# A two-layer transformer on eight cores: a new order in three stages, and softmax sums kept by VectorE

## The diff under test

The diff has 1,006 lines; this is its core, with the lines that it takes away left out (they stand in the functions above).

- First norm: the copy to bf16 of the next tile is put ahead of the evictions of v on ScalarE, the identity for the transposes is loaded by itself and the other constants after the third tile, and the v projection goes in 64 units of one tile and one block of columns, the first four tiles block by block. The gate weights come in another layout from the host.
- Attention: the matmul against ones is gone. VectorE adds each exponent tile to one of three f32 accumulators; at the end of a chunk one f32 matmul against ones sums over the partitions, and the results rotate through three banks. ScalarE waits for VectorE before it writes a pT buffer again.
- Shared expert's output: the first block's weights are asked for before the shared expert has ended.
- Sign pre-pass: 256 blocks of 128x1024, eight an expert, with five load buffers and four store buffers.
- Second norm and mix: the rows stay in the core. TensorE transposes the normed and the rounded rows, ScalarE evicts them, and the mix stage works from there in four VectorE operations for each of 16 blocks; TensorE takes each block for the first three groups of k and r as it comes. The transposed reads from memory, both copies there, and the joins 3, 4 and 5 are gone; the scan is written in place.

```diff
+def ln_hi(k, a, i):
+
+    r, b = LNT[i][1], ln_base(i)
+    st2 = k.st2 if i % 2 == 0 else k.st3
+    a.wait_ge(k.ln_v, b + 6)
+    a.activation(st2[0:r], st2[0:r], AF.Sqrt).then_inc(k.ln_a, 1)
+    a.wait_ge(k.ln_v, b + 8)
+    if i >= 2:
+        a.wait_ge(k.tr_hi, i - 1)
+    a.activation(k.xb[i % 2][0:r, :], k.xt[i % 2][0:r, :], AF.Copy).then_inc(k.ln_a, 1)
+
 def ln_act(k, a):
+    ln_hi(k, a, 0)
     for i in range(NLN):
...
+        r, dst = LNT[i][1], ln_fm(k, i)
         for half in range(2):
             a.wait_ge(k.tr_hi, i + 1)
...
 def ln_pe(k, t):
+    t.wait_ge(k.ci_ld, 16)
+    for i in range(NLN):
+        _, r, _, own = LNT[i]
...
     qc, kt, q0, diag = TILES[st]
     c = 3 * h + qc
...
+    if st in CHUNK_START and c >= 3:
...
+def sum_step(k, t, c, g):
+
+    w = QW[c % 3]
+    t.wait_ge(k.at_su, g + 1)
+    if c:
+        t.wait_ge(k.at_rc, c)
+    t.matmul(k.pb[7][0:128, 0:w], k.c_onesf[:], k.acc[c % 3][:, 0:w], start=True, stop=True).then_inc(k.at_l, 1)
+
...
+        if gs >= 0 and gs % NST in CHUNK_END:
+            sum_step(k, t, 3 * (gs // NST) + CHUNK_END[gs % NST], gs)
 
...
         a.wait_ge(k.sc_mm, g + 1)
+        if g >= NPT:
+            a.wait_ge(k.at_su, g - NPT + 1)
...
+def at_sum(k, v, g):
+
+    st = g % NST
+    qc, _, q0, _ = TILES[st]
+    c = 3 * (g // NST) + qc
+    acc, p = k.acc[c % 3], k.pT[g % NPT]
+    v.wait_ge(k.sc_ex, g + 1)
+    if st in CHUNK_START and c >= 3:
+        v.wait_ge(k.at_l, c - 2)
+    if qc == 2:
+        v.reduce_sum(acc[:, 0:LB], p[:].rearrange("p (j c) -> p c j", j=8), axis=AX.X).then_inc(k.at_su, 1)
+    elif st in CHUNK_START:
+        v.tensor_copy(acc[:], p[:]).then_inc(k.at_su, 1)
+    else:
+        v.wait_ge(k.at_su, g)
+        v.tensor_add(acc[:, q0:512], acc[:, q0:512], p[:, 0:512 - q0]).then_inc(k.at_su, 1)
+
+def at_norm(k, v, c):
+
+    h, qc = c // 3, c % 3
+    w, lo = QW[qc], h * EXT + QLO[qc]
+    v.wait_ge(k.at_l, c + 1)
+    if c:
+        v.wait_ge(k.at_tm, c)
+    v.reciprocal(k.rl[:, 0:w], k.pb[7][0:128, 0:w]).then_inc(k.at_rc, 1)
+    v.wait_ge(k.at_rc, c + 1)
+    if c:
+        v.wait_ge(k.at_ev, c)
+    v.tensor_mul(k.ot[:, 0:w], k.rl[:, 0:w], k.pb[4 + c % 3][0:128, 0:w]).then_inc(k.at_tm, 1)
+    v.wait_ge(k.at_tm, c + 1)
+    v.tensor_scalar(k.q_all[:, lo:lo + w], k.ot[:, 0:w], k.c_bv[:, h:h + 1], None, ALU.add).then_inc(k.at_ev, 1)
+
 def at_dve(k, v):
...
+    v.memset(k.c_onesf[:], 1.0).then_inc(k.at_on, 1)
+    for g in range(NST * NH + 4):
+        if g < NST * NH:
+            at_sum(k, v, g)
+        gs = g - 3
+        if gs >= 0 and gs % NST in CHUNK_END:
+            at_norm(k, v, 3 * (gs // NST) + CHUNK_END[gs % NST])
 
...
     for ob in range(4):
         for q in range(4):
             ring_load(k, g, G_OS + 6 * ob + q, k.shd.rearrange("(ic p) o -> p ic o", p=128)[:, q * 8:q * 8 + 8, ob * 512:(ob + 1) * 512])
+        if ob == 0:
+            g.wait_ge(k.su_mm, 40)
         for half in range(2):
             ring_load(k, g, G_OS + 6 * ob + 4 + half, k.Wo.rearrange("(cc p) o -> p cc o", p=128)
...
+    a.wait_ge(k.pp_ld[n % NWB], 16 * (n // NWB + 1))
+    if n >= NSG:
+        a.wait_ge(k.pp_st[n % NSG], 16 * (n // NSG))
+    a.activation(k.sgb[n % NSG][:], k.wrf[n % NWB][:], AF.Sign).then_inc(k.pp_a, 1)
     if n:
         a.wait_ge(k.pp_a, 2 * n)
...
+    a.activation(k.ppj[:], k.wrf[n % NWB][:], AF.Abs, accum_out=k.wabs[:, n:n + 1]).then_inc(k.pp_a, 1)
...
+        for n in range(8 * e, 8 * e + 8):
             pp_act(k, a, n)
...
+def n_trans(k, t, ti, kind):
+
+    r = QTS[ti][1]
+    src = (k.xnb, k.xqb)[kind][ti % 2]
+    t.wait_ge(k.n_a, 4 * ti + 3 + kind)
+    for half in range(2):
+        e = 4 * ti + 2 * kind + half
+        if e >= 2:
+            t.wait_ge(k.n_ev, e - 1)
+        for c8 in range(8):
+            c = 8 * half + c8
+            m = t.transpose(k.pbb[6 + half][:, c8 * 128:c8 * 128 + r], src[0:r, c * 128:(c + 1) * 128], k.c_idb[0:r, 0:r])
+        m.then_inc(k.n_tr, 1)
+
 def n_pe(k, t):
...
+    for ti in range(10):
+        if ti < 9:
+            t0, r = QTS[ti]
+            for ob in range(4):
+                n = 4 * ti + ob
+                if n >= 6:
+                    t.wait_ge(k.n_v, NVN * ((n - 6) // 4) + (n - 6) % 4 + 1)
+                w = ring_wait(k, t, G_F2 + ob)
+                for lc in range(8):
+                    m = t.matmul(k.pb[n % 6][0:r, 0:512], k.ylat[:, lc * EXT + t0:lc * EXT + t0 + r],
+                                 w[:, lc * 512:(lc + 1) * 512], start=(lc == 0), stop=(lc == 7))
+                m.then_inc(k.n_mm, 1)
+        if ti:
+            n_trans(k, t, ti - 1, 0)
+            n_trans(k, t, ti - 1, 1)
 
...
+def mix_dve(k, v):
+
+    x3 = k.xn1[:].rearrange("p (c t) -> p c t", t=EXT)
+    v.wait_ge(k.mx_ld, 64)
+    v.wait_ge(k.n_ev, 34)
+    v.wait_ge(k.n_tr, 36)
+    v.wait_ge(k.x1n_st, 144)
+    for i in range(2):
+        v.memset(k.md[i][:, 0:1], 0.0).then_inc(k.mx_v, 1)
+    v.tensor_scalar(k.dfix[:], x3[:, :, LB - 1], k.c_sel[:, 0:1], None, ALU.mult).then_inc(k.mx_v, 1)
+    v.wait_ge(k.mx_v, 3)
+    v.scalar_tensor_tensor(k.dfix[:], x3[:, :, LB + 1], k.c_sel[:, 1:2], k.dfix[:], ALU.mult, ALU.add).then_inc(k.mx_v, 1)
+    v.wait_ge(k.mx_v, 4)
+    v.tensor_sub(k.dfix[:], k.dfix[:], x3[:, :, LB]).then_inc(k.mx_v, 1)
     for cc in range(NCC):
...
+            v.wait_ge(k.mx_v, mixed(cc - 2))
+        v.tensor_sub(d[:, 1:EXT], x[:, 0:EXT - 1], x[:, 1:EXT]).then_inc(k.mx_v, 1)
+        v.wait_ge(k.mx_v, n + 1)
+        v.tensor_copy(d[:, LB:LB + 1], k.dfix[:, cc:cc + 1]).then_inc(k.mx_v, 1)
+        v.wait_ge(k.mx_v, n + 2)
+        v.scalar_tensor_tensor(k.xk[:, cc * EXT:(cc + 1) * EXT], d[:], k.c_mk[:, cc:cc + 1], x, ALU.mult, ALU.add).then_inc(k.mx_v, 1)
+        v.scalar_tensor_tensor(k.xr[:, cc * OWN:(cc + 1) * OWN], d[:, LB:EXT], k.c_mr[:, cc:cc + 1], x[:, LB:EXT], ALU.mult, ALU.add).then_inc(k.mx_v, 1)
...
         wk = ring_wait(k, t, G_KR + 2 * hp)
...
+        if hp == 0:
+            wr = ring_wait(k, t, G_KR + 1)
+            for cc in range(NCC):
+                t.wait_ge(k.mx_v, mixed(cc))
+                kr_k(k, t, wk, 0, cc)
+                kr_k(k, t, wk, 1, cc)
+                kr_r(k, t, wr, 0, cc)
+        else:
+            for j in range(2):
                 t.wait_ge(k.ku_ev, 6 * (hp - 1) + 3 * (j + 1))
+                for cc in range(NCC):
+                    kr_k(k, t, wk, j, cc)
...
```

More of the change, by code:

```diff
@@ L166, in ring_table @@
 def ring_table(k):
-    used = [(k.v_mm, 60 + n // 2 + 1) for n in range(8)]
+    used = [(k.v_mm, 61 + n // 2) for n in range(8)]
     used += [(k.q_mm, h + 1) for h in range(NH)]
@@ L237, in ln_fm, with ln_load @@
     return t[:].rearrange("p (c t) -> p c t", t=width)[:, :, c0:c0 + r]
-def ln_sp(k, s):
[L241 to L247, removed]
+VU = [(vt, ob) for ob in range(4) for vt in range(4)] + [(vt, ob) for vt in range(4, 16) for ob in range(4)]
+VAT = [0, 1, 2, 3, 16, 20, 24, 28, 32, 36, 40, 44, 48, 52, 56, 60, 62, 64]
+def ln_load(k, s, i):
+    r0, r, _, own = LNT[i]
+    s.dma_start(out=k.xt[i % 2][0:r, :], in_=k.x_all[r0:r0 + r, :]).then_inc(k.ln_ld[i % 2], 16)
+def ln_sp(k, s):
+    ln_load(k, s, 0)
+    s.dma_start(out=k.c_idb[:], in_=k.identb.ap()).then_inc(k.ci_ld, 16)
+    ln_load(k, s, 1)
+    for i in range(2, NLN):
+        if i == 3:
             s.dma_start(out=k.c_idf[:], in_=k.ident.ap()).then_inc(k.c_ld, 16)
-            s.dma_start(out=k.c_idb[:], in_=k.identb.ap()).then_inc(k.c_ld, 16)
             s.dma_start(out=k.c_bias[:], in_=k.attn_bias).then_inc(k.c_ld, 16)
@@ L287, in ln_act, with v_evict @@
                          AF.Copy).then_inc(k.hi_ev, 1)
[L288 to L303, removed]
+        if i + 1 < NLN:
+            ln_hi(k, a, i + 1)
+        for n in range(VAT[i - 1] if i else 0, VAT[i]):
+            v_evict(k, a, n)
+    for n in range(VAT[16], 64):
+        v_evict(k, a, n)
+def v_evict(k, a, n):
+    vt, ob = VU[n]
+    a.wait_ge(k.v_mm, n + 1)
+    if n >= 4:
+        a.wait_ge(k.v_st[n % 4], 16 * (n // 4))
+    a.activation(k.vst[n % 4][:], k.pb[4 + n % 4][0:128, 0:512], AF.Copy).then_inc(k.v_ev, 1)
+    a.wait_ge(k.v_ev, n + 1)
+    a.dma_start(out=k.s_v[2 * ob:2 * ob + 2, vt].rearrange("q p c -> p q c"),
+                in_=k.vst[n % 4][:].rearrange("p (q c) -> p q c", q=2)).then_inc(k.v_st[n % 4], 16)
 def ln_dve(k, v):
@@ L345, in ln_pe @@
 def ln_pe(k, t):
-    t.wait_ge(k.c_ld, 16 * NCL)
[L347 to L364, removed]
@@ new lines, in ln_pe @@
+    for i in range(NLN):
+        _, r, _, own = LNT[i]
+        t.wait_ge(k.ln_a, 2 * i + 2)
+        if i:
+            t.wait_ge(k.hi_ev, 2 * i)
+        for c in range(NCC):
+            m = t.transpose(k.pbb[c // 8][:, (c % 8) * 128:(c % 8) * 128 + r], k.xb[i % 2][0:r, c * 128:(c + 1) * 128], k.c_idb[0:r, 0:r])
+        m.then_inc(k.tr_hi, 1)
+        if own:
+            t.wait_ge(k.ln_v, ln_base(i) + 9)
+            if i:
+                t.wait_ge(k.lo_ev, 2 * i)
+            for c in range(NCC):
```

(149 more changed lines are left out.)

205 lines of the change are left out of this document (50 added, 155 removed).

## The program it belongs to

```python
xn = layernorm(x)                                              # layer 0
x = x + attention(xn) + moe_ffn(xn)
xn = layernorm(x)                                              # layer 1
x = x + linear_scan_mix(xn) + bit_ffn(xn)

def attention(xn):                         # 16 heads of 128, ALiBi bias, causal
    q, k, v = heads(xn @ Wq), heads(xn @ Wk), heads(xn @ Wv)
    p = softmax(mask(q @ k.T / sqrt(128) + alibi))
    return (p @ v) @ Wo

def moe_ffn(xn):                           # 32 experts, 8 of them per row, and a shared one
    cw = gate(sigmoid(xn @ gate_w.T))
    x_lat = xn @ fc1.T
    y = sum_e (relu2(x_lat @ w1[e].T) * cw[:, e]) @ w2[e].T    # computed for all rows
    return y @ fc2.T + relu2(xn @ shared_up.T) @ shared_down.T

def linear_scan_mix(x):
    xx = shift(x) - x                      # row before it
    k, r = (x + xx * mix_k) @ Wk.T, (x + xx * mix_r) @ Wr.T
    state = scan(state * w + relu(k))
    return layernorm((state * r) @ Wv.T)

def bit_ffn(x):                            # rows rounded to 8 bits, weights to their signs
    h = gelu(quant(rmsnorm(x)) @ (sign(w1) * mean(abs(w1))).T + b1)
    return quant(rmsnorm(h)) @ (sign(w2) * mean(abs(w2))).T + b2
```

## Where the time went without the edit

| of the profiled execution | |
|---|---|
| its time, its span | 6018.73 us, 6017.3 us |
| spans of the eight cores | 5937.2 to 6017.3 us |
| granted clock of TensorE | 0.924 (cores 0 to 3), 0.934 (cores 4 to 7) |
| TensorE, VectorE, ScalarE, GpSimd busy | 87%, 31%, 27%, 4% |
| DMA | 717.32 MB, mean 119 GB/s |
| chain that ended last, by engine | TensorE 71%, DMA 14%, VectorE 5%, ScalarE 4%, issue 3% |
| first norm and v | until 457.2 us |
| attention, from the last q matmul to the first of the shared expert | 621.6 to 1295.3 us |
| experts, from their first matmul in the chain to the last | 2063.5 to 4072.3 us |
| second norm and mix, to the first matmul of k | 4072.9 to 4419.8 us |
| projections of k and r | 4419.8 to 4753 us |

### Its profile

The page is one execution under the profiler, slowest core; times in us unless marked ns, Lnnn a source line. Parts: engine busy times, 40 slices in busy tenths (PEclk is TensorE's granted clock), DMA queues, the critical chain, the costliest instruction groups (busy, mean ns, idle before and its releaser), DMA issues.

```text
span 6017.3 us, 74303 instructions; the slowest of 8 cores (5937.2 to 6017.3 us)
## 1 busy us (share of the span) xinstructions
PE 5215.6 (87%) x28675; PEld 2395.8 (40%) x28675; DVE 1865.3 (31%) x3021; ACT 1637.7 (27%) x2485; POOL 253.7 (4%) x364
## 2 busy tenths in 40 slices
PE   4777999999899979999999999995059899998887
PEld 2334333444333434444444444442024444443333
DVE  2312122220000123333333333335643226566100
ACT  1221345541100144444444443111001113224100
POOL 0001000000000000000000000000000000000000
PEclk8788999999999989999999999997579998887898
DMA  5216212236544588897888876429635664565322
GB/s 114 64 54 73 25 25 28 36 42 71 83 84 91 110 205 206 193 214 177 217 192 191 214 181 144 76 45 134 107 45 70 97 143 138 179 191 205 128 91 84
DMA packets 393159, 717.32 MB, mean 119 GB/s; under 512 B 123209, under 2 KB 273865, under 8 KB 347570
## 3 DMA queue, kind: packets, MB, share of 16 engines
q0 software_dynamic: 234256, 320.92, 33.4%
q1 hardware_dynamic: 141154, 383.26, 21.1%
q10 hardware_dynamic: 17408, 8.39, 0.5%
HBM read 805.68 MB, written 151.40 MB: 159 GB/s over the span
## 4 chain that ended last, share of the span: by engine, by line
PE 71%; DMA 14%; DVE 5%; ACT 4%; issue 3%; SPq 1%; DVEq 0%; ACTq 0%; another core or an unknown queue 0%; POOL 0%; POOLq 0%
PE pb L871 14%; PE pb L886 9%; PE pb L1306 8%; PE pb L1500 6%; PE pb L677 5%; PE pb L378 4%; PE pb L530 4%; PE pb L753 4%; DMA wrf<-f1w 3%; PE pb L1163 3%; DMA wrf<-f2w 3%; PE pb L1173 3%; PE pb L468 2%; DMA wr<-Wo 2%; PE pb L761 2%
## 5 line engine op out<-in xcount | busy, mean ns | idle before, releaser
L871 PE MATMUL pb<-x_lat,wr 128*128 128x512 bf16 (+1 forms) x6144 | 973.2, 321 | 100.3 <-ACT hx L909 96.7
L886 PE MATMUL pb<-hx,wr 128*128 128x512 bf16 (+1 forms) x6144 | 948.9, 317 | 0.0
L871 PEld LDWEIGHTS pb<-x_lat,wr 128*128 128x128 bf16 x6144 | 464.9, 99 | 603.7 <-issue 133.2
L886 PEld LDWEIGHTS pb<-hx,wr 128*128 128x128 bf16 x6144 | 459.1, 98 | 484.7
L909 ACT ACTIVATE hx<-pb 128x512 bf16<-128x512 f32 (+1 forms) x768 | 304.5, 474 | 1176.9 <-PE pb L871 1176.9
L1500 PE MATMUL pb<-wr,xq 128*128 128x512 bf16 x2048 | 480.9, 399 | 66.4 <-DVE rsb L1544 51.4
L1306 PE MATMUL pb<-xq1f,wr 128*128 128x512 bf16 x2048 | 499.2, 413 | 0.0
L944 DVE TENSOR_TENSOR y_acc<-y_acc,pb 128x512 f32<-128x512 f32 x720 | 339.9, 527 | 501.9 <-PE pb L886 501.9
L922 DVE TENSOR_TENSOR hx<-hx 128x1088 bf16<-128x1088 bf16 x256 | 185.4, 724 | 696.8 <-ACT hx L909 696.8
L847 ACT ACTIVATE sgb<-wrf 128x2048 bf16<-128x2048 f32 x128 | 245.1, 1915 | 461.2 <-DMA wrf<-f1w 238.5
L624 ACT ACTIVATE pT<-pb,c_bias 128x512 bf16<-128x512 f32 x448 | 284.0, 646 | 285.7 <-PE pb L551 121.8
(11 more groups left out here) (229 smaller groups left out, 4640.4 us busy)
## 6 DMA issues: line engine op xcount, KB each, us to landing
wr<-w1g POOLq DMA_DIRECT2D x64, 1024.0 KB, 11.2
wrf<-f1w SPq DMA_DIRECT2D x64, 1024.0 KB, 13.2
wr<-w2g POOLq DMA_DIRECT2D x64, 1024.0 KB, 12.6
s_sgn<-sgb SPq DMA_DIRECT2D x128, 512.0 KB, 10.7
wrf<-f2w SPq DMA_DIRECT2D x64, 1024.0 KB, 12.3
wr<-s_sgn POOLq DMA_DIRECT2D x64, 1024.0 KB, 5.7
s_h<-hs SPq DMA_DIRECT2D x46, 512.0 KB, 5.0
hb<-s_h SPq DMA_DIRECT2D x46, 512.0 KB, 5.4
```

What stands on the lines that cost most here:

```text
L871: m = t.matmul(k.pb[m_grp(u) + si][0:128, 0:wd], w[:, lc * 512 + (j % 4) * 128:lc * 512 + (j % 4) * 128 + 128], k.x_lat[:, lc * EXT + s0:l ...
L886: m = t.matmul(k.pb[m_grp(u) + si][0:128, 0:wd], w[:, ic * 512 + (j % 4) * 128:ic * 512 + (j % 4) * 128 + 128], k.hx[e % 2][:, ic * EXT + ...
```

## Forecast, written ahead of the run

TensorE was taken as the bound where it is not waiting. Savings of 150, 90, 100, 60 and 20 us sum to 420, minus some 30: 390 saved, so 5620 us, range 5530 to 5730.

## On the chip

Faster: a run takes 6.6% less time than it did.

The changed kernel is faster: the ratio of its time to that of the kernel before is 0.9338, with a 95% interval of 0.9248 to 0.9428. The profiled execution took 5608.41 us with a span of 5606.8 us (before: 6018.73 and 6017.3), and the spans of its eight cores lie between 5556.0 and 5606.8 us. In many executions of either kernel the cores of one die held a lower granted clock for part of the time: the ratios leave these executions out, the medians over all of them (6016.49 us after, 6016.84 us before) say nothing, and where an experiment's profile has such cores, the others are named and read.

A forecast was written before the change was run, and what follows sets the result against it.

The forecast's parts named there:

- Second norm and mix: Join before the k projection, 198.7 us: some 80 us stay; norm loop gives about 30 more; 150 us saved.
- Pre-pass: TensorE's 96.7 us wait for hx, from ScalarE standing at loads: about 90 us should go with five buffers ahead.
- First norm: The 53.2 us wait for gate weights goes, and about 50 of 92.0 us for xb: 100 us saved.
- Attention: Sum matmuls give 110 us, f32 matmuls cost 34; VectorE's 460 us is close to the stage's 590: 60 us saved.
- The smaller terms: Joins removed and weights asked for earlier: 20 us saved.
- The 30 us taken off for transposes and new waits: Some 30 us of cost for transposes and new waits, subtracted from the summed savings.
- The way to the other side: Each of 464 exponent tiles waits on VectorE; 1 us more each costs 464 us, ending about 6150; slower: chance 0.02.

## Looking back

### Why the prediction was right in sum and wrong in one term

The main cause of the faster kernel is that TensorE no longer stands still in three places; each was put back alone in the changed kernel. With the old second norm and mix the kernel took 5766 us instead of 5608, and that stretch 686 us instead of 523: there TensorE had stood 198.7 us at a join (a point where all engines wait for each other) while rows were read back transposed and mixed, and now takes each mixed block as it comes. With the old first norm that stage took 493 us instead of 370. With the old sign pre-pass the experts took 2008 us instead of 1933. These three, 163, 123 and 75 us, are nearly all of the 383 us by which the stages got shorter. With attention alone put back that stage took 674 us instead of 677, and the kernel 0.937 of the time before, with the whole change 0.9338; the intervals overlap: attention's part brought nothing to its stage.

Point by point:

- Second norm and mix: 150 us were forecast, the stages gave 162. Of the join's 198.7 us some 80 were to stay, and the loop of the norm was to give about 30. On core 1 of both profiles (685 us before, 521 after) waits of 35.4 us for the mixed blocks stayed, and TensorE's idle time in the norm fell by 27 us, from 72.6 to 45.8. Against this its busy time in these stages rose by 30 us, from 393.9 to 423.8, with the new transposes.
- Pre-pass: 90 us were forecast, the stage gave 82 (75 when it was put back alone). TensorE's wait for ScalarE, of which about 90 us were to go, fell only from 96.7 to 41.8 us on the slowest cores, because the first piece, 42 us ahead of the second expert, has stayed. These cores gained 74 us in the stage; what goes beyond the 55 us of this wait is busy time: the experts' first matmul groups have the same 6144 matmuls in 954.3 us instead of 973.2, with a granted clock of 0.99 over the stage instead of 0.98.
- First norm: 100 us were forecast, the stage gave 127 (124 without the two cores of the kernel before that ran it at a lower clock, 123 when it was put back alone). The two waits, for the gate weights (53.2 us) and for the rows' bf16 copies (92.0), went by 111.6 us, to nothing and to 33.6; a new wait of 21.7 us for evictions took part of this back, and smaller ones went, so that TensorE's idle time before the gate fell by 101 us, as forecast. What was left out is the clock: with fewer stops TensorE's granted clock in the norm and v rose from 0.86 to 0.95, and its busy time fell from 292 to 261 us for the same 1440 matmuls.
- Attention: 60 us were forecast, it took 3.5 us more. This is the step that failed: "close, and a chunk's normalization makes bursts, so I count 60 us saved". VectorE's load, an add for each exponent tile, was sized rightly (460 us forecast, 448 measured), and TensorE's busy time did fall, from 632 to 610 us. But the burst was taken as a load and not as a wait in TensorE's own order. The sums of a head's last two chunks stand one tile apart in one result bank, and the second waits for an inversion of 3.36 us: 40.8 us in 16 waits. Around them the granted clock fell, 0.91 over the stage instead of 0.97. With that one sum put five tiles later, and nothing else changed, attention took 616 us, 57 less than before: the gain that had been forecast was there, and a wait of 40.8 us with the clock behind it ate all of it.
- The smaller terms: 20 us were forecast for joins and earlier weights; the shared expert, its output and the output of the scan together are 16 us shorter (8.1, 4.3 and 3.6), which no run ties to these edits. The 30 us taken off for transposes and new waits were needed: they are in the stages' gains above.

So the time, 5608 us against 5620 forecast, was near by luck: the waits that were to go in the three places went, but the sum holds errors that cancel: the parts other than attention were to give 330 us with the 30 taken off and gave 387, 57 more, and attention gave 64 less than its 60. The stages come to 383 us, against 390 forecast. The way to the other side, a round trip of 1 us more for every exponent tile, did not happen: ScalarE's waits for VectorE in attention are 40.3 us in all.

### What to carry to other kernels

When work moves from a busy engine to an idle one, the load of the idle engine is the smaller question; look for the place where the busy engine's program waits for a single answer from it, and put other work of the busy engine between question and answer. Buffers for a side task need not end its waits: it is enough that a burst with its waits fits into the stretch of the main work beside it (36.8 us did not fit into 29.5, 28.3 did). A short repeated wait of TensorE can cost its own length once more in slower matmuls behind it; whether it does is read from the granted clock, not from the length of the wait.

### What the runs showed of the hardware that had not been expected

In attention of the changed kernel waits of 2.2 to 3.4 us were followed by 3 to 17 us at the lower clock. Behind one of 2.18 us a 128x512 bf16 matmul took 0.63 us and ahead of it 0.38 us, with a granted clock of 0.61 over the 13 us around it. Without these waits the same 2713 matmuls had 28.5 us less idle time and 29.4 us less busy time on the slowest cores. The Trainium skill (TensorE: Matmul & The Clock Gate, section "HAM oscillation — how this bites in real kernels") describes this as a loop whose every turn starts at half clock because of the wait ahead of it; this trace agrees, with 0.91 over the stage and one dip a head. The waits of that section's example are for a DMA and longer, some 3 to 5 us; here 2.18 us were enough.

The length of a wait does not settle what follows it. In attention of the kernel before TensorE waited eight times for 2.25 to 2.29 us; four of these waits had some 3 us at the lower clock behind them, and four had none. The stretch around one without a dip (at 1019.01 us, core 1), and one around a wait of 2.6 us in the changed kernel:

```profile
1016.50:1030.00 13.50, 11.24 (x58) 5.15 (x57) 3.51 (x6) 6.30 (x11) 0.00 (x0) 1.00 0.29 78
992.50:1005.50 13.00, 10.53 (x47) 4.79 (x47) 10.27 (x16) 6.14 (x11) 0.00 (x0) 0.87 0.03 3
```

The granted clock is 1.00 in the first and 0.87 in the second (columns: us, busy us of TensorE, its weight loads, VectorE, ScalarE and GpSimd with counts, granted clock, DMA share, GB/s). No run here shows what makes the difference.

The lower clock was also seen outside of any wait: in the kernel before, core 1 ran its first sign matmul without idle time at a granted clock of 0.81 to 0.86 for some 350 us (5000 to 5350 us), while cores 2 to 7 had 1.00 in that stretch. That cost 57 us (525 against 468). No core of the changed kernel's profile shows it in that stage (467.6 to 468.3 us), and it is no part of the change.
